# Two graph layers on one core: node stages with work on other engines, earlier row loads, paired transfers, scatters without bounds

### What is the reference?

```python
edge_index = jnp.stack([src, dst])
x = _layernorm(x + _L0_gnn_ref(x, edge_attr_3, edge_attr_64, ..., edge_index), axis=-1)
x = _layernorm(x + _L1_gnn_ref(x, node_vec1, edge_attr_4, edge_attr_8, ..., src, dst), axis=-1)

# layer 0, per node (agg: messages summed per node)
out_s = agg_s @ W_out_s + skip_s
out_v = jnp.einsum('nmi,mk->nki', agg_v, W_out_v) + skip_v
fs = jax.nn.silu(out_s[:, :MUL0])
gate = jax.nn.sigmoid(out_s[:, MUL0:MUL0 + 32])
gv = gate[:, :, None] * out_v
# layer 1, per node
angle = 0.1 * (ms @ W3) * node_attr * (1.0 / np.sqrt(MUL0 + MUL1))
return cos * sc + sin * conv
```

### What was edited?

In the node stage of layer 0 the sums' vector part of the second half of a group is added by VectorE in PSUM and not by a product with the identity on TensorE, and the last of four normalizations goes from ScalarE to GpSimd. The first rows of each node stage (8 groups, in layer 1 seven transfers of two groups) are loaded once all features of the edge stage are up, before the scatters end. In layer 1 each load and each store moves two groups. The eight angle steps of layer 1 are put at other turns. The scatters lose their bounds check.

```diff
+        TWOS, AHEAD = RING // 2, (8, 7)
...
+        def two_groups(dram, turn):
+            return dram[0:NODES, :].rearrange("(g p j) w -> g p (j w)", p=P, j=2 * J)[turn.n]
...
+        def load_x_ahead(sp, L):
+            unroll, total = (RING, GROUPS) if L.k == 0 else (TWOS, GROUPS // 2)
+            for n in range(AHEAD[L.k]):
+                load_x(sp, L, Turn(0, n, unroll, total))
...
+        def sync_nodes1(sp, L):
+            ahead = AHEAD[1]
+            def turn(s):
+                u = s.plus(ahead)
+                if u.exists:
+                    b = u.slot(TWOS)
+                    if u.back(TWOS):
+                        sp.wait_ge(L.y_ready, 2 * (u.n - TWOS) + 2)
+                    if u.back(ahead):
+                        load_x(sp, L, u)
+                    sums = node_sums[:, 2 * b * J * OUT1:2 * (b + 1) * J * OUT1]
+                    sp.dma_start(sums, two_groups(L.sums, u)).then_inc(node_loaded[TWOS + b], 16)
+                u = s.plus(-2)
+                if u.exists:
+                    sp.wait_ge(L.norm_ready, 2 * u.n + 2)
+                    sp.dma_start(two_groups(L.out_dram, u), node_y_two[u.slot(Y_RING // 2)]).then_inc(node_stored[u.slot(TWOS)], 16)
...
@@ sync @@
             sync_edges(sp, layers[0])
+            sp.wait_ge(layers[0].features_up, PAIRS)
+            load_x_ahead(sp, nodes[0])
             sp.wait_ge(layers[0].scattered, 64 * QUADS)
-            sync_nodes(sp, nodes[0])
+            sync_nodes0(sp, nodes[0])
             sync_edges(sp, layers[1])
+            sp.wait_ge(layers[1].features_up, PAIRS)
+            sp.wait_ge(layers[1].geo_ready, PAIRS)
+            wait_stored(sp, nodes[0])
+            load_x_ahead(sp, nodes[1])
             sp.wait_ge(layers[1].scattered, 64 * QUADS)
-            sync_nodes(sp, nodes[1])
+            sync_nodes1(sp, nodes[1])
@@ pool_edges, scatter @@
                         L.sums, bass.IndirectOffsetOnAxis(ap=L.sidx[:, 4 * q + tile:4 * q + tile + 1], axis=0),
-                        L.acc[q % ACC_SLOTS][:, pos, :], None, bounds_check=TABLE - 1, oob_is_err=True, compute_op=ALU.add,
+                        L.acc[q % ACC_SLOTS][:, pos, :], None, compute_op=ALU.add,
@@ pool_nodes0 @@
+                t = s.plus(-3)
+                if t.exists:
+                    b, j = t.slot(2), J - 1
+                    wait_apart(pool, L.shift_ready, t.n + 1)
+                    gp.tensor_scalar(L.x[t.slot(RING)][:, j, 0:D], node_y[t.slot(Y_RING)][:, j, :], node_rstd[b][:, j:j + 1],
+                                     node_shift[b][:, j:j + 1], ALU.mult, ALU.add).then_inc(L.last_normed, 1)
@@ pool_nodes1 @@
-                angle_stages(s, {4: (0,), 5: (3,), 6: (5,), 7: (7,)})
+                angle_stages(s, {3: (0,), 4: (3,), 5: (6,)})
@@ pe_nodes @@
-                        if L.k == 0:
+                        summed = L.k == 0 and h == 0
+                        if summed:
                             mm(o[:, two, 96:192], ident[:, :], L.agg[a][:, two, 96:192], start=True, stop=False)
@@ act_nodes @@
-                    for j in range(J):
+                    for j in range(J - 1 if L.k == 0 else J):
@@ dve_nodes0 @@
+                    two = o_psum[b][:, 2:4, 96:192]
+                    v.tensor_tensor(two, two, L.agg[a][:, 2:4, 96:192], ALU.add)
                     v.tensor_tensor(node_t[b][:, :, :], o_psum[b][:, :, 0:96], L.agg[a][:, :, 0:96], ALU.add).then_inc(L.t_ready, 1)
```

More of the change, by code:

```diff
@@ L277, in build_gnn @@
                   for b in range(Y_RING)]
+        node_y_two = [arena[:, 2 * RING * SLOT + b * 2 * J * D:2 * RING * SLOT + (b + 1) * 2 * J * D] for b in range(Y_RING // 2)]
         node_gate = [sb("node_gate%d" % b, [P, J, V]) for b in range(2)]
@@ L293, in build_gnn, with of_first, x_loaded, sums_loaded @@
         node_loaded, node_stored = ring("node_loaded", RING), ring("node_stored", RING)
-        def served(L, t):
-            earlier_layer = len(range(t.slot(RING), GROUPS, RING)) if L.k == 1 else 0
-            return t.round + 1 + earlier_layer
+        def of_first(b):
+            return len(range(b, GROUPS, RING))
+        def x_loaded(L, t):
+            if L.k == 0:
+                return node_loaded[t.slot(RING)], 32 * (t.round + 1)
+            two = t.over(2)
+            b = two.slot(TWOS)
+            return node_loaded[b], 32 * of_first(b) + 16 * (two.round + 1)
+        def sums_loaded(L, t):
+            if L.k == 0:
+                return x_loaded(L, t)
+            two = t.over(2)
+            b = TWOS + two.slot(TWOS)
+            return node_loaded[b], 32 * of_first(b) + 16 * (two.round + 1)
+        def two_stored(two):
+            b = two.slot(TWOS)
+            return node_stored[b], 16 * of_first(b) + 16 * (two.round + 1)
         def node_layer(k):
@@ L313, in node_layer @@
             L.agg_ring = node_sums[:, 0:L.agg_slots * J * L.sums_w].rearrange("p (b j w) -> p b j w", j=J, w=L.sums_w)
-            L.loaded, L.stored = node_loaded, node_stored
             L.xt_done, L.xt_ready, L.o_done = sem(n("xt_done")), sem(n("xt_ready")), sem(n("o_done"))
@@ L320, in node_layer @@
                 L.t_ready, L.silu_ready, L.tanh_ready = sem(n("t_ready")), sem(n("silu_ready")), sem(n("tanh_ready"))
-                L.gated_ready = sem(n("gated_ready"))
+                L.gated_ready, L.last_normed = sem(n("gated_ready")), sem(n("last_normed"))
             else:
@@ L328, in build_gnn, with group @@
         nodes = [node_layer(0), node_layer(1)]
-        def group(dram, turn, w):
+        def group(dram, turn):
             return dram[0:NODES, :].rearrange("(g p j) w -> g p (j w)", p=P, j=J)[turn.n]
+        def two_groups(dram, turn):
+            return dram[0:NODES, :].rearrange("(g p j) w -> g p (j w)", p=P, j=2 * J)[turn.n]
         ACC_ORDER = (0, 3, 1, 2)
@@ L371, in sync_edges, with load_x, sync_nodes0 @@
                         zero1 += 1
-        def sync_nodes(sp, L):
-            lead = 8 if L.k == 0 else 14
+        def load_x(sp, L, t):
+            b = t.slot(RING if L.k == 0 else TWOS)
+            if L.k == 0:
+                sp.dma_start(node_x[:, b, :, :].rearrange("p j w -> p (j w)"), group(L.x_dram, t)).then_inc(node_loaded[b], 16)
+            else:
+                sp.dma_start(node_x[:, 2 * b:2 * b + 2, :, :].rearrange("p b j w -> p (b j w)"), two_groups(L.x_dram, t)).then_inc(node_loaded[b], 16)
+        def load_x_ahead(sp, L):
+            unroll, total = (RING, GROUPS) if L.k == 0 else (TWOS, GROUPS // 2)
+            for n in range(AHEAD[L.k]):
+                load_x(sp, L, Turn(0, n, unroll, total))
+        def sync_nodes0(sp, L):
+            ahead = AHEAD[0]
             def turn(s):
-                t = s.plus(lead)
+                t = s.plus(ahead)
                 if t.exists:
                     b, a = t.slot(RING), t.slot(L.agg_slots)
-                    if t.back(RING):
-                        if L.k == 0:
[L382 to L386, removed]
+                    if t.back(ahead):
+                        if t.back(RING):
+                            sp.wait_ge(node_stored[b], 16 * t.round)
+                        load_x(sp, L, t)
+                    if t.back(L.agg_slots):
                         sp.wait_ge(L.t_ready, t.n - L.agg_slots + 1)
                         sp.wait_ge(L.o_done, t.n - L.agg_slots + 1)
-                    sp.dma_start(L.agg_flat[a], group(L.sums, t, L.sums_w)).then_inc(L.loaded[b], 16)
+                    sp.dma_start(L.agg_flat[a], group(L.sums, t)).then_inc(node_loaded[b], 16)
                 t = s.plus(-3)
@@ L393, in turn @@
                     sp.wait_ge(L.norm_ready, t.n + 1)
-                    res = L.x[b] if L.k == 0 else node_y[t.slot(Y_RING)][:, :, :]
-                    sp.dma_start(group(L.out_dram, t, L.out_w), res.rearrange("p j w -> p (j w)")).then_inc(L.stored[b], 16)
-            run_turns(sp, GROUPS, RING, lead, 3, turn)
-        def wait_stored(engine, L):
-            for b in range(RING):
-                engine.wait_ge(L.stored[b], 16 * (L.k + 1) * len(range(b, GROUPS, RING)))
+                    sp.wait_ge(L.last_normed, t.n + 1)
+                    sp.dma_start(group(L.out_dram, t), L.x[b].rearrange("p j w -> p (j w)")).then_inc(node_stored[b], 16)
+            run_turns(sp, GROUPS, RING, ahead, 3, turn)
+        def sync_nodes1(sp, L):
[14 more added lines that the diff above has]
+                    sp.dma_start(two_groups(L.out_dram, u), node_y_two[u.slot(Y_RING // 2)]).then_inc(node_stored[u.slot(TWOS)], 16)
+            run_turns(sp, GROUPS // 2, TWOS, ahead, 2, turn)
+        def wait_stored(engine, L):
+            if L.k == 0:
+                for b in range(RING):
+                    engine.wait_ge(node_stored[b], 16 * of_first(b))
+            else:
+                for b in range(TWOS):
+                    engine.wait_ge(node_stored[b], 16 * (of_first(b) + len(range(b, GROUPS // 2, TWOS))))
         @block.sync
@@ L471, in pool_rstd @@
             if t.back(2):
```

(45 more changed lines are left out.)

### What does the profiler show before the change?

One profiled execution on the slowest core, in us unless ns is written; L12 is line 12 of the kernel. 1 busy time (PEld: TensorE's weight loads), 2 busy tenths in 40 slices (PEclk: granted clock), 3 DMA queues, 4 the chain that ended last, 5 costly groups with the idle time before them and its releaser, 6 DMA issues.

```text
span 2837.0 us, 65541 instructions
## 1 busy us (share of the span) xinstructions
PE 2450.5 (86%) x18244; PEld 2331.4 (82%) x18244; DVE 2080.1 (73%) x9067; ACT 1785.9 (63%) x4087; POOL 2118.2 (75%) x2139
## 2 busy tenths in 40 slices
PE   6999999766629999999997988888886799999997
PEld 5888999756629999999996988888885788888886
DVE  5767788534416787888786776666664799999998
ACT  3444555322208899999896444444442699999998
POOL 7842677777866676777676688888886688899888
PEclk9999999877869999999998999999998899999999
DMA  9999999877549899999894445454544899999994
GB/s 361 412 414 318 262 230 234 177 147 148 84 46 329 298 314 303 300 319 307 301 315 161 70 73 76 72 75 73 75 73 71 309 318 317 316 315 316 317 317 174
DMA packets 324751, 648.07 MB, mean 228 GB/s; under 512 B 41264, under 2 KB 146736, under 8 KB 316336
## 3 DMA queue, kind: packets, MB, share of 16 engines
q1 hardware_dynamic: 248144, 576.92, 60.8%
q0 software_dynamic: 75264, 67.79, 17.1%
q10 hardware_dynamic: 1120, 0.88, 0.1%
HBM read 338.00 MB, written 307.42 MB: 228 GB/s over the span
## 4 chain that ended last, share of the span: by engine, by line
PE 56%; issue 17%; DMA 9%; POOL 7%; DVE 6%; ACT 4%; SPq 1%; POOLq 1%; DVEq 0%; ACTq 0%
PE wide L647 8%; PE wide L624 6%; PE wide L722 6%; PE wide L721 5%; DMA sums<-zeros 5%; PE wide L719 4%; PE wide L671 4%; PE wide L668 4%; PE wide L657 3%; ACT arena L838 3%; PE wide L634 3%; PE wide L625 3%; PE wide L706 3%; PE wide L707 3%; DVE wide L1057 2%
## 5 line engine op out<-in xcount | busy, mean ns | idle before, releaser
L455 POOL DMA_INDIRECT sums<-arena,sidx x392 | 644.9, 1645 | 282.7 <-issue 188.1
L838 ACT ACTIVATE arena<-arena,node_shift,node_rstd 128x160 f32<-128x160 f32 x1568 | 684.5, 510 | 13.2 <-POOL node_shift L581 10.5
L721 PE MATMUL wide<-w_skip_s,same 128*128 128x96 f32 (+1 forms) x3136 | 586.3, 269 | 60.1 <-DVE arena L1068 59.9
L722 PE MATMUL wide<-w_skip_v,same 128*128 128x96 f32 x3136 | 631.3, 283 | 0.0
L721 PEld LDWEIGHTS wide<-w_skip_s,same 128*128 128x128 f32 x3136 | 498.3, 192 | 99.8 <-issue 99.3
L473 POOL TENSOR_TENSOR node_rstd<-node_varp,minus_half 128x4 f32<-128x4 f32 x392 | 398.0, 1015 | 210.3 <-DVE node_varp L1042 158.2
L722 PEld LDWEIGHTS wide<-w_skip_v,same 128*128 128x128 f32 x3136 | 480.1, 193 | 0.0
L823 ACT ACTIVATE same<-wide 128x1024 f32<-128x1024 f32 x392 | 393.3, 1004 | 89.2 <-PE wide L707 89.2
L755 ACT ACTIVATE wx<-wide 128x896 f32<-128x896 f32 (+1 forms) x196 | 164.4, 839 | 401.8 <-PE wide L625 401.8
L985 DVE BATCH_NORM_STATS2 node_stats<-arena 128x6 f32<-128x160 f32 x1568 | 392.0, 315 | 0.1
L706 PE MATMUL wide<-ident,arena 128*128 128x128 f32 x1568 | 365.9, 274 | 1.8 <-DMA arena<-sums 1.8
(11 more groups left out here) (112 smaller groups left out, 5324.8 us busy)
## 6 DMA issues: line engine op xcount, KB each, us to landing
sums<-zeros SPq DMA_DIRECT2D x32, 2376.0 KB, 22.3
arena<-sums SPq DMA_DIRECT2D x196, 384.0 KB, 5.1
sums<-zeros SPq DMA_DIRECT2D x132, 483.0 KB
arena<-in_x_rows SPq DMA_DIRECT2D x196, 322.0 KB, 4.2
x_rows<-arena SPq DMA_DIRECT2D x196, 322.0 KB, 3.9
arena<-x_rows SPq DMA_DIRECT2D x196, 322.0 KB, 3.8
arena<-sums SPq DMA_DIRECT2D x196, 322.0 KB, 4.9
out_rows<-arena SPq DMA_DIRECT2D x196, 320.0 KB, 3.5
```

The costliest lines, as they stand in the source:

```text
L455: gp.indirect_dma_start(L.sums, bass.IndirectOffsetOnAxis(ap=L.sidx[:, 4 * q + tile:4 * q + tile + 1], axis=0), L.acc[q % ACC_SLOTS][:, po ...
L721: mm(o[:, j, 0:so], xT[:, j * P:(j + 1) * P], ws[:, 0:so], start=L.k == 1, stop=L.k == 1)
L722: last = mm(o[:, j, so:so + V3], xT[:, (J + j) * P:(J + j + 1) * P], wv[:, :], start=L.k == 1, stop=L.k == 1 or j % 2 == 1)
L838: last = f(res[:, j, :], y[:, j, :], ACT.Identity, bias=node_shift[b][:, j:j + 1], scale=node_rstd[b][:, j:j + 1])
```

### How long did it take before?

| | |
|---|---|
| median of 3 runs | 2825.99 us (2822.41 to 2826.76) |
| profiled execution, own time | 2838.76 us |
| its span | 2837.0 us |
| busy: PE, DVE, ACT, POOL | 2450.5, 2080.1, 1785.9, 2118.2 us |
| scatters' instructions (L455) | from 253.4 to 848 us in layer 0, 1599 to 2189 us in layer 1 |
| four scatters, with nothing between (800 to 845 us) | 10.0 us, of it 3.5 us for the last one to land |
| PE in 2180 to 2190 us | busy 0 of 10 us |

### What happened to the run time?

Slower: a run takes 0.62% more time than it did.

| | before | changed |
|---|---|---|
| median | 2829.13 us (19 runs) | 2846.41 us (2831.66 to 2856.68, 19 runs) |
| ratio to before | | 1.0062, 95% interval 1.0051 to 1.0074 |
| span of the profiled execution | 2837.0 us | 2847.8 us |

A forecast was written before the change was run, and what follows sets the result against it. It took layer 0's node stage as held by TensorE, layer 1's by VectorE with DMA share 0.95, and the edge stages by GpSimd's scatter issue. Sum: 2826 - 38 - 12 - 37 = 2739 us, range 2600 to 2790.

The forecast's parts named there:

- layer 1's node stage keeps VectorE's work: Node stage of layer 1: VectorE's work is unchanged, so the steady part gains next to nothing.
- Layer 0's node stage: Node stage of layer 0: relieving TensorE and ScalarE brings a group from 3.40 to about 3.2 us, 38 us gained.
- The 3.40 us a group: Node stage of layer 0 before the change: 103 groups in 350 us, the time per group the forecast started from.
- 0.335 us less for one sum: Node stage of layer 0: one of two 192-column sums leaves TensorE, which falls to about 2.97 us a group.
- The floor set by the DMA engines: Node stage of layer 0: the DMA engines need 0.93 x 3.40 = 3.16 us a group.
- what the prediction had for VectorE, 3.04: Node stage of layer 0: with an added half-width add of about 0.3 us, VectorE rises to about 3.04 us a group.
- Its last product, 0.2 x 196: Node stage of layer 0: 0.2 us a group times 196, given as 38 us gained.
- Early row loads: Node stage of layer 1: rows loaded during the last scatters shorten its fill, estimated at 12 us.
- Scatter bounds: Edge stages of both layers: dropping the check saves an assumed 0.1 us per scatter on GpSimd, about 37 us.
- The strongest way to end slower: Layer 0's node stage: GpSimd's last-quarter normalization far exceeds 0.45 us, 3.6 us a group, 2850 us; slower overall given 0.04.

### Why was the prediction wrong?

**What happened.** The kernel became slower, 2829.1 to 2846.4 us, because the code of VectorE's two node loops is fetched from memory again in every round of 16 groups, and the change made both loops suffer more from it. The fetches come in packets of 8.2 KB, and by VectorE's count of instructions one comes every 128: a block. A loop that lay in three blocks ran without fetches, and one that touched four was fetched anew each round. With 55 and 9 idle memsets (one instruction each) put ahead of the two loops in VectorE's program, so that each lies in three blocks, the changed kernel took 2741.6 us; the kernel before, its loops brought into three blocks each by 80 and 30 memsets, took 2802.9. So the change is worth 61 us, placement cost the old kernel 24 to 26 us and costs the changed one 101 to 105 (2846.4 - 2741.6 is 105; by the ratios to the kernel before, 1.0062 and 0.9703, it is 101). Placement is where the loops lie in VectorE's program. The difference of about 80 us eats the 61 and leaves the 17 that were measured.

By stage, from the profiled executions (to the last normalization of layer 0; from there to the last scatter of layer 1; from there to the end):

| kernel | first | second | third |
|---|---|---|---|
| before | 1533.7 us | 653.6 us | 649.7 us |
| changed | 1513.4 us | 658.1 us | 676.3 us |
| before, both loops well placed | 1500.8 us | 651.1 us | 647.6 us |
| changed, both loops well placed | 1452.6 us | 658.0 us | 627.8 us |

The prediction's sum was a gain of 87 us: 38 in layer 0's node stage, 12 by earlier row loads, 37 by scatters without a bounds check. That the well-placed changed kernel took 2741.6 us, where 2739 was predicted, is chance: 26 of its 88 us are the repair of the old kernel's placement.

**The missing term was the one that decided.** The prediction said that layer 1's node stage keeps VectorE's work and so gains next to nothing in its steady part. This is the step that failed. The work was indeed kept, but that part lost 4.0 us a round (49.95 to 53.96 us), 40 us in ten rounds. VectorE's loop there had 310 instructions before and has 309 now; instructions added in layer 0 pushed it some eight instructions over a block's end. Each round VectorE stands still 3.5 us at the branch back, TensorE runs dry, and its granted clock falls to 0.5 for some microseconds. Moving the loop by 64 memsets gave 2805.0 us, with clock 1.00 and no instruction packets in the steady part; moving the loop of the old kernel by 56 gave 2881.9 us and the same stalls. This is shown both ways.

The Trainium skill's page "Runtime: NRT & Kernel Launch", section Instruction fetch mechanics, says that a taken branch whose target is outside the code the engine holds waits for a DMA fetch of the target. The trace agrees: 4.0 us from VectorE's branch to its next instruction at 2399.3 us, with one packet of instructions fetched at the branch and one 2 us later. The page gives blocks of 16 KiB, two of them held; here the packets are 8.2 KB, and the placements that ran without fetches are those within three such blocks. The measurement decides.

**Layer 0's node stage: the mechanism was right, and masked.** The prediction gave 38 us for taking a sum from TensorE and a normalization from ScalarE. As the kernel stood, the first column fell by 20.3 us, but ten rounds of the steady part gave only 6.8 of them (55.06 to 54.38 us each). With placement out of the way the column fell by 48.2 us, 41 of them in ten rounds (52.53 to 48.41 us each). The step that failed is again the one not made, a stall at the branch. In the old kernel VectorE had slack (294 of 350 us busy when well placed), so of its stall only 2.0 to 2.5 us a round reached the end. After the change VectorE is as full as TensorE (349.9 and 350.0 of 350), a stall of much the same length (4 us) costs 6.0 us, and TensorE's clock, 1.00 in the old kernel, is 0.93 on average. Moving work onto an engine also exposes that engine's stalls.

Three sizes in that step were off. The 3.40 us a group it started from held some of that stall: well placed, the old kernel needed 3.28. TensorE was given 0.335 us less for one sum, but the rows show four such products a group (412 in 103 groups), of which two went; with TensorE full in both well-placed kernels, a group fell by 0.26 us. The floor set by the DMA engines, 3.16 us a group, was sized too high: it took a busy share of 0.93 as work that cannot shrink, and the well-placed kernel ran 3.03 us a group at 348 GB/s. These 3.03 us are close to what the prediction had for VectorE, 3.04. (Its last product, 0.2 x 196, is 39 and not 38.)

**Early row loads: right size, most of it paid back.** Forecast 12 us. From layer 1's last scatter to the end of VectorE's first counted round it takes 125.7 us in the old kernel and 115.0 in the changed one, both well placed; 0.9 of the 10.7 is a shorter round. But the stretch up to that last scatter takes 6.9 us more. The chain of waits of the changed kernel shows it, three quads in a row (start us, us, what):

```profile
2135.50 3.44 DMA sums<-arena,sidx
...
2145.34 9.98 DMA sums<-arena,sidx
...
2161.69 3.42 DMA sums<-arena,sidx
```

The seven row transfers of 644 KB are issued from 2139 us on, and the scatter at 2145.34 lands 6.5 us later than its neighbours. In the well-placed changed kernel one takes 10.26 us at the same place, with 3.40 and 3.42 beside it.

**Scatter bounds: 37 us forecast, nothing gained.** The prediction gave the check 0.1 us of the 0.64 us by which a scatter's issue is dearer than a gather's. This is the other step that failed, and the largest miss that placement doesn't explain: a scatter's median is 1580 ns with the check and 1581 without. The whole difference has another source, which no run here takes apart.

**The strongest way to end slower** was named as GpSimd's normalization taking too long, at 2850 us. It took 0.480 us, near the 0.45 expected, and nothing waited for it; that 2850 lies near the measured 2846 is chance. The true way was not considered, although the trace of before had it: in layer 0's steady part VectorE stood still for "issue" four times in 1000 to 1400 us, 4.8 us at the longest, and 36 instruction packets passed.

### What carries over to other kernels?

A loop that nearly fills what an engine holds of its code can change its time by 10% with a few dozen instructions anywhere ahead of it (here 41, and a round of 49.1 us became one of 54.0). So when a change makes a steady loop slower by a fixed amount per round, look at idle time put down to "issue" right after the branch and at the packets of the instruction queues before blaming the work, and judge changes to such kernels with the loops placed alike on both sides. And before moving work to an engine that has slack, ask what stalls of that engine the slack was hiding.

### What was unexpected in the hardware?

- VectorE's branch back cost 4.0 us when its loop spanned four blocks of 128 instructions; 3.5 us of idle, five packets of 8.2 KB per round. All twelve loop placements of the six kernels follow the rule of three blocks. The boundary was read off the fetch times and never tried to the instruction; a loop of 378 instructions that ran without fetches in three blocks of 128, 384 in all, leaves it three instructions of room on either side.
- A stall of about 4 us on VectorE cost up to 6.0 us a round; TensorE's clock stayed at 0.5 for some 3 to 10 us behind it.
- Transfers of two groups lowered the DMA engines' busy share in layer 1 from 0.95 to 0.86 at a slightly higher rate (316 to 322 GB/s), in half as many packets (28207 for 128.95 MB, where it was 55359 for 126.52). What they do to a round's time no run shows apart from the other changes of that stage.
